# Weight steps rounded and split two at a time, with the ring sizes and the stage schedule moved around them

## Chip, cores and metric

The kernel runs on one core of a Trainium2 chip. The metric is the device time of one execution in microseconds. The engines are TensorE (PE in the profile, its weight loads are PEld), VectorE (DVE), ScalarE (ACT), GpSimd (POOL) and SyncE (SP), which here only issues transfers.

## What is computed

One layer over 128 nodes of 768 features, in float32. `_L0_gnn_ref` is a graph attention network of two layers (8 heads, then one), `_L0_mix_ref` a linear attention with 12 heads, `_L0_ffn_ref` a small feed-forward net with 48 hidden units:

```python
xn = _layernorm(x, axis=-1)
x = x + _L0_gnn_ref(xn, W1, a_src1, a_dst1, b1, W2, a_src2, a_dst2, b2, edge_index) \
      + _L0_mix_ref(xn[None], qkv_w, qkv_b, proj_w, proj_b, proj_mat)[0]
x = x + _L0_ffn_ref(_layernorm(x, axis=-1)[None], in_weight, in_bias, out_weight)[0]
```

One graph layer is this; the edges are 4096 pairs of nodes:

```python
h = (x @ W).reshape(n, H, C)
e = leaky_relu(alpha_s[src] + alpha_d[dst], 0.2)
e = exp(e - segment_max(e, dst)[dst])
alpha = e / (segment_sum(e, dst)[dst] + EPS)
out = segment_sum(h[src] * alpha, dst) + b
```

## The kernel before

Nearly all the bytes are weights: 120 tiles of 128 x 768 float32 (384 KB each), called steps. The order of the steps is `GROUPS`: head 0 (steps 0 to 5), q, k, v (6 to 23), heads 1 to 7 (24 to 65), layer 2 (66 to 113), output projection (114 to 119). SP loads weight `u` into ring `raw` of `RAW` places.

A step on PE is one of two kinds. A whole step (listed in `WHOLE`) multiplies the float32 weights as they are, 4 matmul instructions. A split step uses the faster rounded type: ACT rounds the weight into `w_hi` (line 326), DVE subtracts to get the remainder `w_lo` (line 498), and PE makes three products of rounded parts (line 714, 6 matmuls). `w_hi` and `w_lo` are rings of `PARTS` places. A place of `raw` is free when the remainder is done (split) or when PE is done (whole).

All five engines run a written-out order. PE, ACT and DVE each loop over the same iteration number `i` = 0 to 119. In iteration `i` PE computes step `i` and then its stages for `i`; ACT does its stages for `i` and then rounds weight `i + LEAD_HI` (6 ahead); DVE does its stages for `i` and then the remainder of weight `i + LEAD_LO` (5 ahead).

The stages are the attention of each head. `BESIDE_AT` says how many steps behind the head's last step each one stands (`HEAD_AT` for head 0, `TAIL_AT` for layer 2). In order: take (ACT copies h), scores (DVE, two dot products, line 525), row (PE, line 739), add_scores (ACT, line 355), maximum (DVE), exponent (ACT), normalise (DVE), scale_att (ACT), turn_att (PE, 744), turned_att (ACT), aggregate (PE, line 752, into the PSUM tile `wk`), add_b1 (ACT, six instructions, line 379, frees `wk`), elu_exp (ACT), elu (DVE), hidden_hi (ACT, line 391), hidden_lo (DVE, line 562). Where stages of several heads fall on one iteration, the earlier head comes first.

The linear attention is done for six pairs of its heads, starting at `PAIR_STARTS`: pair_features (PE, line 762, into `wk`) and features (DVE, line 570, frees `wk`) at the start, pair_products (PE, 776) three steps on, keep_att (ACT, 396) two on, pair_num (PE, 785) and divide (DVE, 575) five on. Its result `ao` is turned on PE (`AO_TURN`), rounded by ACT (`AO_HI`) and split by DVE (`AO_LO`). Every user of `wk` waits until the user before it has let it go (`take_wk`).

Apart from weights SP loads the attention vectors of each head (`vecs`, 768 KB, read by scores), and once b1, pm and the bias rows (`smalls`).

Of the kernel before, what the change touches and what calls it, by code (L numbers as in the profile page):

```python
# [5 lines left out]
ALU = mybir.AluOpType  # L6
# [37 lines left out]
RAW = 12  # L44
PARTS = 7
# [9 lines left out]
NTH_SPLIT = [s for s in range(len(STEPS)) if SPLIT[s]]  # L55

# [8 lines left out]
HEAD_AT = dict(zip(STAGES, (1, 8, 12, 12, 12, 13, 13, 14, 16, 15, 17, 18, 19, 20, 22, 25)))  # L65
BESIDE_AT = dict(zip(STAGES, (1, 2, 5, 4, 5, 6, 6, 7, 9, 8, 10, 10, 13, 14, 16, 19)))
# [20 lines left out]
COUNT_AT, COUNTED_AT = 4, 9  # L87
SMALLS_AFTER, VECS_AFTER, FIRST_VECS_AFTER = 8, 14, 14
# [8 lines left out]
def build_gps_layer(nc, x, src, dst, w1, w2, qkv, proj, vectors, b1, rows, pm, w_in, b_in, w_out, out):  # L97
    ctx = ExitStack()
    with ctx:
# [93 lines left out]
        x_landed, edges_landed, small_landed, ffn_landed = sem("x_landed"), sem("edges_landed"), sem("small_landed"), sem("ffn_landed")  # L193
# [27 lines left out]
        SMALLS = 5  # L221
# [26 lines left out]
        def _(sp):  # L248
            sp.dma_start(x_sb[0:P // 2, :], x[0:P // 2, :]).then_inc(x_landed, 16)
            sp.dma_start(ends[:, 0, :], src).then_inc(edges_landed, 16)  # L250
            smalls = [(b1_sb[:, :, :], b1), (pm_sb[0:MD, :], pm), (pm_sb[MD:P, :], pm),
                      (row_sb[0:ROWS, :], rows), (row_sb[LOW:LOW + ROWS, :], rows)]
            ffn_arrays = [(w_in_sb[:, :, :], w_in), (b_in_sb[:, :], b_in), (w_out_sb[0:HID, :], w_out)]
            for u in range(LOADS):
                if u >= RAW:
# [17 lines left out]
                if u == SMALLS_AFTER:  # L273
                    sp.wait_ge(rows_clear, 1)
# [16 lines left out]
        def _(pool):  # L291
# [11 lines left out]
            pool.wait_ge(ident_ready, 1)
            for r in range(4):
                nc.gpsimd.tensor_scalar(pick[:, r, :], ones[:, :], ident[:, r:r + 1], ident[:, LOW + r:LOW + r + 1],
                                        ALU.mult, ALU.add).then_inc(pick_ready, 1)
            pool.wait_ge(pick_ready, 4)

            nc.gpsimd.tensor_scalar(pick[:, 3, :], pick[:, 3, :].bitcast(F32), ident[:, ROWS - 1:ROWS],
                                    ident[:, LOW + ROWS - 1:LOW + ROWS], ALU.add, ALU.add).then_inc(pick_ready, 1)  # L310
# [572 lines left out]
```

## Time and profile before

| what | value |
|---|---|
| median of 3 runs | 192.69 us (192.67 to 192.77) |
| profiled execution | 191.55 us, of which the span is 189.8 us |
| granted TensorE clock | 0.998 of full speed |
| busy: PE, PEld, DVE, ACT, POOL | 93%, 85%, 84%, 73%, 4% |
| moved by DMA | 55.75 MB, mean 294 GB/s |

The profile is of one execution. The span runs from the first recorded work to the last; the execution's own time is 1.75 us longer. Times in a timeline count from the span's start. In brackets behind an instruction stands how long its engine had been idle and what ended that.

### The profile page before, as it was taken

What the parts mean: (1) busy time and instruction counts of PE and PEld (TensorE: products, weight loads), DVE (VectorE), ACT (ScalarE), POOL (GpSimd) and SP (SyncE); (2) the same over time, 40 slices, a digit from 0 to 9 for tenths busy, and PEclk for the clock granted to TensorE, in tenths of its full rate; (3) what the DMA queues carried; (4) which work ended last, traced back from release to release, by engine and by line L of the source; (5) the groups of instructions that cost most, each with busy time, mean ns of one, the idle gap of its engine ahead of it and who ended that gap; (6) DMA issues with size and microseconds to landing.
All of it is one profiled execution on the core that took longest, in us unless ns stands there. A gap on an engine that the chain in (4) does not pass through costs nothing.

```text
span 189.8 us, 3073 instructions
## 1 busy us (share of the span) xinstructions
PE 177.3 (93%) x1069; PEld 161.6 (85%) x1069; DVE 159.6 (84%) x267; ACT 139.3 (73%) x245; POOL 7.4 (4%) x20
## 2 busy tenths in 40 slices
PE   6699989999999999999999979779999999999973
PEld 6558989997979888889888979569999999999841
DVE  0799989977889879799999995999899997997252
ACT  3256969899265696969889799589999875784440
POOL 8500000000000000000000000000000000000010
PEclk9999999999999999999999999999999999999999
DMA  5999999999959999798969779099999999900002
GB/s 136 348 389 355 407 401 401 401 398 405 368 205 280 374 294 339 230 325 276 348 234 317 300 227 401 35 303 398 352 400 401 401 403 401 385 27 0 0 0 83
DMA packets 19922, 55.75 MB, mean 294 GB/s; under 512 B 2698, under 2 KB 3082, under 8 KB 19908
## 3 DMA queue, kind: packets, MB, share of 16 engines
q1 hardware_dynamic: 19684, 55.36, 80.2%
q10 hardware_dynamic: 224, 0.21, 0.4%
q8 instruction: 8, 0.13, 0.3%
q14 instruction: 6, 0.05, 0.1%
HBM read 55.17 MB, written 0.39 MB: 293 GB/s over the span
## 4 chain that ended last, share of the span: by engine, by line
PE 75%; DMA 8%; DVE 7%; ACT 6%; issue 2%; POOL 0%; DVEq 0%; ACTq 0%
PE acc L714 57%; DMA raw<-in_qkv_dram 6%; PE wk L752 4%; PE wk L762 3%; PE small L776 3%; DMA x_sb<-in_x_dram 2%; ACT w_hi L326 2%; DVE w_lo L498 2%; PE small L785 1%; DVE dump L525 1%; PE plane L739 1%; PE wk L631 1%; ACT yt L379 1%; PE small L831 1%; PE small L810 1%
## 5 line engine op out<-in xcount | busy, mean ns | idle before, releaser
L498 DVE TENSOR_TENSOR w_lo<-raw,w_hi 128x768 fp32r<-128x768 f32 x108 | 98.6, 953 | 6.8 <-ACT w_hi L326 6.2
L326 ACT CAST w_hi<-raw 128x768 fp32r<-128x768 f32 x108 | 87.5, 846 | 11.3 <-PE acc L714 5.8
L714 PE MATMUL acc<-w_hi,xT_hi 128*128 128x384 f32 x108 | 30.5, 363 | 0.0
L714 PE MATMUL acc<-w_lo,xT_hi 128*128 128x384 f32 x108 | 27.6, 336 | 0.0
L714 PE MATMUL acc<-w_hi,xT_lo 128*128 128x384 f32 x108 | 27.6, 335 | 0.0
L714 PE MATMUL acc<-w_hi,hid_hi 128*128 128x384 f32 x96 | 25.1, 342 | 0.5 <-DVE w_lo L498 0.4
L714 PE MATMUL acc<-w_lo,hid_hi 128*128 128x384 f32 x96 | 24.4, 335 | 0.0
L714 PE MATMUL acc<-w_hi,hid_lo 128*128 128x384 f32 x96 | 24.4, 335 | 0.0
L714 PEld LDWEIGHTS acc<-w_hi,xT_hi 128*128 128x128 f32 x108 | 18.0, 190 | 2.2 <-issue 1.3
L714 PEld LDWEIGHTS acc<-w_lo,xT_hi 128*128 128x128 f32 x108 | 19.5, 188 | 0.0
L714 PEld LDWEIGHTS acc<-w_hi,xT_lo 128*128 128x128 f32 x108 | 19.5, 188 | 0.0
L525 DVE CUSTOM_DVE_ANT_0 dump<-h,vecs 128x768 f32<-128x768 f32 x18 | 17.2, 956 | 1.4 <-ACT h L348 1.0
L714 PEld LDWEIGHTS acc<-w_hi,hid_hi 128*128 128x128 f32 x96 | 16.8, 189 | 1.1 <-issue 1.1
L714 PEld LDWEIGHTS acc<-w_lo,hid_hi 128*128 128x128 f32 x96 | 17.4, 188 | 0.0
L714 PEld LDWEIGHTS acc<-w_hi,hid_lo 128*128 128x128 f32 x96 | 17.3, 188 | 0.0
L714 PE MATMUL acc<-raw,xT 128*128 128x384 f32 x48 | 17.0, 490 | 0.0
L379 ACT ACTIVATE yt<-wk,b_sb 128x128 f32<-128x128 f32 x48 | 13.2, 373 | 2.0 <-PE wk L752 2.0
L714 PEld LDWEIGHTS acc<-raw,xT 128*128 128x128 f32 x48 | 8.7, 190 | 4.6 <-issue 0.3
L752 PE MATMUL wk<-attT,h 128*128 128x128 f32 x96 | 12.0, 275 | 0.0
L752 PEld LDWEIGHTS wk<-attT,h 128*128 128x128 f32 x96 | 11.8, 191 | 0.0
L391 ACT ACTIVATE hid_hi<-hf,columns 128x768 fp32r<-128x768 f32 x8 | 7.6, 944 | 2.1 <-DVE hf L556 2.0
L348 ACT COPY h<-acc 128x768 f32<-128x768 f32 x9 | 7.3, 808 | 1.2 <-PE acc L714 1.2
(112 smaller groups left out, 189.4 us busy)
## 6 DMA issues: line engine op xcount, KB each, us to landing
raw<-in_w_dram SPq DMA_DIRECT2D x96, 384.0 KB, 7.1
raw<-in_qkv_dram SPq DMA_DIRECT2D x18, 384.0 KB, 9.9
vecs<-in_vectors_dram SPq DMA_DIRECT2D x9, 768.0 KB, 4.7
raw<-in_proj_dram SPq DMA_DIRECT2D x6, 384.0 KB, 7.3
out_dram<-yt SPq DMA_DIRECT2D x1, 256.0 KB, 2.0
x_sb<-in_x_dram SPq DMA_DIRECT2D x1, 192.0 KB, 3.2
x_sb<-in_x_dram ACTq DMA_DIRECT2D x1, 192.0 KB, 4.1
w_in_sb<-in_w_in_dram SPq DMA_DIRECT2D x1, 144.0 KB, 7.4
```

The source lines that it names most:

```text
L326: nc.scalar.copy(w_hi[:, n % PARTS, :], raw_of(s)).then_inc(hi_done, 1)
L348: nc.scalar.copy(halves(h[:, c % 2, :]), blocks(acc[g % 2])).then_inc(h_ready, 1)
L379: last = nc.scalar.activation(yt[:, t * P:(t + 1) * P], block(wk, t), ACT.Identity, bias=b1_sb[:, c, t:t + 1], scale=1.0)
L391: nc.scalar.activation(hid_hi[:, c * TB:(c + 1) * TB, :].rearrange("p t n -> p (t n)"), hf[:, :], ACT.Identity, bias=minus_one[:, 0:1], sc ...
L498: nc.vector.tensor_tensor(w_lo[:, n % PARTS, :], raw_of(s), w_hi[:, n % PARTS, :].bitcast(F32), ALU.subtract).then_inc(lo_done, 1)
L525: return nc.vector.tensor_tensor_reduce(out=dump[:, :], in0=h[:, c % 2, :], in1=vecs[:, a, :], scale=1.0, scalar=0.0, op0=ALU.mult, op1=AL ...
L631: last = nc.tensor.transpose(block(wk, t), tile[:, t * P:(t + 1) * P], ident[:, :])
L714: last = nc.tensor.matmul(bank[:, a, 0:HALF], left, right[:, a * HALF:(a + 1) * HALF], start=opens and k == 0, stop=closes and k == len(pa ...
L739: nc.tensor.matmul(plane[:, 0:P], alpha[:, 0:1].broadcast_to([P, P]), ident[:, :], start=True, stop=True).then_inc(row_psum, 1)
L752: last = nc.tensor.matmul(block(wk, t), h[:, c % 2, cols], attT[:, :], start=True, stop=True)
L762: last = nc.tensor.matmul(wk[:, h, m * MF:(m + 1) * MF], pm_sb[rows_, m * P:(m + 1) * P], qkT[rows_, t, :, :].rearrange("p a n -> p (a n)" ...
L776: last = nc.tensor.matmul(small[:, h * P:(h + 1) * P], feats[:, h, k_at:k_at + P], feats[:, h, q_at:q_at + P], start=(m == 0), stop=(m == 1))
```

## The change

Two neighbouring split steps are rounded in one ACT instruction and get their remainders in one DVE instruction (`RUNS`, 53 runs of two steps each). A run is made in the iteration in which its second step was due. `lo_done` and `hi_done` count runs. The ring `raw` shrinks from 12 to 10 places, those of `w_hi` and `w_lo` grow from 7 to 8. Whole steps are 14 where there were 12, other ones.

Head stages from row on move 2 steps back (head 0: 5 steps, scores too), the pairs 3 steps, the output turn from step 65 to 74. The vectors of head 0 are loaded behind weight 18 instead of 14, pm and b1 behind 20 instead of 8, the two edge arrays behind weights 0 and 1. x comes in two column halves instead of two row halves, with a semaphore each. Clearing and the `pick` masks move from POOL to DVE's start. The scaling of b1 and pm leaves `counts` (iteration 9) for `scaled` (iteration 18).

```diff
-RAW = 12
-PARTS = 7
+RAW = 10
+PARTS = 8
-WHOLE = (0, 1, 2, 3, 4, 27, 33, 38, 43, 48, 53, 58)
+WHOLE = (0, 1, 2, 3, 4, 5, 38, 39, 46, 47, 54, 55, 62, 63)
+def runs_of_two():
+    runs, n = [], 0
+    while n < len(NTH_SPLIT):
+        s = NTH_SPLIT[n]
+        two = n + 1 < len(NTH_SPLIT) and NTH_SPLIT[n + 1] == s + 1 and n % PARTS != PARTS - 1 and s % RAW != RAW - 1
+        runs.append((s, 2 if two else 1))
+        n += runs[-1][1]
+    return runs
-HEAD_AT = dict(zip(STAGES, (1, 8, 12, 12, 12, 13, 13, 14, 16, 15, 17, 18, 19, 20, 22, 25)))
-BESIDE_AT = dict(zip(STAGES, (1, 2, 5, 4, 5, 6, 6, 7, 9, 8, 10, 10, 13, 14, 16, 19)))
+HEAD_AT = dict(zip(STAGES, (1, 13, 17, 17, 17, 18, 18, 19, 21, 20, 22, 23, 24, 25, 27, 30)))
+BESIDE_AT = dict(zip(STAGES, (1, 2, 7, 6, 7, 8, 8, 9, 11, 10, 12, 12, 15, 16, 18, 21)))
-PAIR_STARTS = (27, 33, 41, 47, 53, 59)
+PAIR_STARTS = (30, 36, 44, 50, 56, 62)
-AO_TURN, AO_HI, AO_LO = (PAIR_STARTS[-1] + k for k in (6, 7, 6))
+AO_TURN, AO_HI, AO_LO = (PAIR_STARTS[-1] + k for k in (12, 13, 14))
-COUNT_AT, COUNTED_AT = 4, 9
-SMALLS_AFTER, VECS_AFTER, FIRST_VECS_AFTER = 8, 14, 14
+COUNT_AT, COUNTED_AT, SCALED_AT = 4, 9, 18
+ROWS_AFTER, SMALLS_AFTER, VECS_AFTER, FIRST_VECS_AFTER = 8, 20, 14, 18
...
-            sp.dma_start(x_sb[0:P // 2, :], x[0:P // 2, :]).then_inc(x_landed, 16)
+            sp.dma_start(x_sb[:, 0:HALF], x[:, 0:HALF]).then_inc(x_landed, 16)
-                        sp.wait_ge(lo_done, SPLITS_BY[split[-1]])
+                        sp.wait_ge(lo_done, RUN_OF[split[-1]] + 1)
...
-            def split_hi(s):
+            def round_run(r):
+                s, k = RUNS[r]
                 n = SPLITS_BY[s] - 1
-                wait_raw(act, s)
-                if n >= PARTS:
-                    act.wait_ge(step_done, NTH_SPLIT[n - PARTS] + 1)
-                nc.scalar.copy(w_hi[:, n % PARTS, :], raw_of(s)).then_inc(hi_done, 1)
+                for t in range(s, s + k):
+                    wait_raw(act, t)
+                if n + k > PARTS:
+                    act.wait_ge(step_done, NTH_SPLIT[n + k - 1 - PARTS] + 1)
+                nc.scalar.copy(w_hi[:, n % PARTS:n % PARTS + k, :], raw[:, s % RAW:s % RAW + k, 0, :]).then_inc(hi_done, 1)
-            act.dma_start(x_sb[P // 2:P, :], x[P // 2:P, :]).then_inc(x_landed, 16)
+            act.dma_start(x_sb[:, HALF:D], x[:, HALF:D]).then_inc(x_landed_2, 16)
-                if i + LEAD_HI < len(STEPS) and SPLIT[i + LEAD_HI]:
-                    split_hi(i + LEAD_HI)
+                if i + LEAD_HI in RUN_ENDING:
+                    round_run(RUN_ENDING[i + LEAD_HI])
...
+            nc.vector.memset(row_sb[:, :], 0.0).then_inc(rows_clear, 1)
+            nc.vector.memset(w_out_sb[:, :], 0.0).then_inc(ffn_clear, 1)
+            nc.vector.memset(f_hid[:, :], 0.0).then_inc(ffn_clear, 1)
+            for r in range(4):
+                nc.vector.tensor_scalar(pick[:, r, :], ones[:, :], ident[:, r:r + 1], ident[:, LOW + r:LOW + r + 1],
+                                        ALU.mult, ALU.add).then_inc(pick_ready, 1)
+            def scaled():
+                dve.wait_ge(small_landed, 16 * SMALLS)
+                nc.vector.tensor_scalar(b1_sb[:, :, :], b1_sb[:, :, :], 1.0, None, ALU.add).then_inc(bias_ready, 1)
+                nc.vector.tensor_scalar(pm_sb[:, :], pm_sb[:, :], float(MF) ** -0.5, None, ALU.mult)
+            def remainder_run(r):
+                s, k = RUNS[r]
                 n = SPLITS_BY[s] - 1
-                dve.wait_ge(hi_done, n + 1)
-                nc.vector.tensor_tensor(w_lo[:, n % PARTS, :], raw_of(s), w_hi[:, n % PARTS, :].bitcast(F32),
+                at = slice(n % PARTS, n % PARTS + k)
+                dve.wait_ge(hi_done, r + 1)
+                nc.vector.tensor_tensor(w_lo[:, at, :], raw[:, s % RAW:s % RAW + k, 0, :], w_hi[:, at, :].bitcast(F32),
                                         ALU.subtract).then_inc(lo_done, 1)
-                if i + LEAD_LO < len(STEPS) and SPLIT[i + LEAD_LO]:
-                    split_lo(i + LEAD_LO)
+                if i + LEAD_LO in RUN_ENDING:
+                    remainder_run(RUN_ENDING[i + LEAD_LO])
...
-                    pe.wait_ge(lo_done, n + 1)
+                    pe.wait_ge(lo_done, RUN_OF[s] + 1)
```

## Rows read from the trace of the kernel before

**Rows 1.** The page, busy us of each engine with its share.

```profile
PE 177.3 (93%) x1069; PEld 161.6 (85%) x1069; DVE 159.6 (84%) x267; ACT 139.3 (73%) x245; POOL 7.4 (4%) x20
```

**Rows 2.** Timeline of PEld: start, length, instruction, idle before it.

```profile
27.63 0.64 PEld L631 LDWEIGHTS wk<-ident,qk 128*128 128x128 f32 x6 [0.84 <-ACT qk L416]
...
112.98 0.64 PEld L631 LDWEIGHTS wk<-ident,scratch 128*128 128x128 f32 x6 [1.28 <-DVE scratch L576]
...
121.73 0.30 PEld L739 LDWEIGHTS plane<-ident,alpha 128*128 128x128 f32 x2 [1.54 <-DVE alpha L525]
...
123.67 0.30 PEld L714 LDWEIGHTS acc<-w_hi,hid_hi 128*128 128x128 f32 x2 [0.72 <-issue]
...
128.17 0.14 PEld L744 LDWEIGHTS plane<-ident,att 128*128 128x128 f32 x1 [1.40 <-ACT att L364]
```

**Rows 3.** Chain that ended last, heads: start, length, what.

```profile
84.35 0.89 PE small L776 x8
85.24 1.04 PE acc L714 x6
86.28 1.34 PE wk L752 x12
...
88.67 0.22 PE plane L739 x2
88.89 0.39 PE small L785 x4
89.28 1.34 PE acc L714 x4
90.63 1.06 PE wk L762 x8
```

**Rows 4.** Timeline of ACT over the same stages, one head on.

```profile
96.06 0.37 ACT L396 COPY pair_att<-small 128x256 f32<-128x256 f32 x1 [0.63 <-PE small L776]
96.33 1.57 ACT L326 CAST w_hi<-raw 128x768 fp32r<-128x768 f32 x2
97.80 0.94 ACT L391 ACTIVATE hid_hi<-hf,columns 128x768 fp32r<-128x768 f32 x1
98.64 1.64 ACT L379 ACTIVATE yt<-wk,b_sb 128x128 f32<-128x128 f32 x6
100.14 0.40 ACT L355 ACTIVATE score<-plane,alpha 128x128 f32<-128x128 f32 x1
100.39 0.87 ACT L326 CAST w_hi<-raw 128x768 fp32r<-128x768 f32 x1
```

**Rows 5.** Timeline of DVE, from divide to the end of scores.

```profile
101.12 0.17 DVE L575 RECIPROCAL mrec<-small 128x2 f32<-128x2 f32 x1
...
101.52 0.95 DVE L498 TENSOR_TENSOR w_lo<-raw,w_hi 128x768 fp32r<-128x768 f32 x1
102.39 0.28 DVE L547 CUSTOM_DVE_ANT_0 score<-expo,count 128x128 f32<-128x128 f32 x1
...
102.80 1.23 DVE L570 TENSOR_SCALAR scratch<-wk 128x1024 f32<-128x1024 f32 x1
...
107.41 0.95 DVE L525 CUSTOM_DVE_ANT_0 dump<-h,vecs 128x768 f32<-128x768 f32 x1
...
109.29 0.95 DVE L498 TENSOR_TENSOR w_lo<-raw,w_hi 128x768 fp32r<-128x768 f32 x1
```

**Rows 6.** Start: DMA issues (us to landing), then a group of instructions.

```profile
raw<-in_w_dram SPq DMA_DIRECT2D x96, 384.0 KB, 7.1
...
x_sb<-in_x_dram SPq DMA_DIRECT2D x1, 192.0 KB, 3.2
x_sb<-in_x_dram ACTq DMA_DIRECT2D x1, 192.0 KB, 4.1
...
L305 POOL TENSOR_SCALAR pick<-ones,ident 128x128 fp32r<-128x128 f32 x4 | 1.7, 448 | 0.0
```

**Rows 7.** Timeline of ACT at weights 15 and 16.

```profile
25.07 1.81 ACT L326 CAST w_hi<-raw 128x768 fp32r<-128x768 f32 x2 [1.79 <-DMA raw<-in_qkv_dram]
```

More of the change, by code:

```diff
@@ L55 @@
 NTH_SPLIT = [s for s in range(len(STEPS)) if SPLIT[s]]
+def runs_of_two():
[6 more added lines that the diff above has]
+    return runs
+RUNS = runs_of_two()
+RUN_OF = {s + k: r for r, (s, n) in enumerate(RUNS) for k in range(n)}
+RUN_ENDING = {s + n - 1: r for r, (s, n) in enumerate(RUNS)}
 WARM_START, WARM_END = 13, 0
@@ L219, in build_gps_layer @@
         dve_chain = sem("dve_chain")
-        SMALLS = 5
+        SMALLS = 3
         ROWS, LOW = 5, 32
@@ L248, in _ @@
         def _(sp):
-            sp.dma_start(x_sb[0:P // 2, :], x[0:P // 2, :]).then_inc(x_landed, 16)
-            sp.dma_start(ends[:, 0, :], src).then_inc(edges_landed, 16)
-            smalls = [(b1_sb[:, :, :], b1), (pm_sb[0:MD, :], pm), (pm_sb[MD:P, :], pm),
-                      (row_sb[0:ROWS, :], rows), (row_sb[LOW:LOW + ROWS, :], rows)]
+            sp.dma_start(x_sb[:, 0:HALF], x[:, 0:HALF]).then_inc(x_landed, 16)
+            row_arrays = [(row_sb[0:ROWS, :], rows), (row_sb[LOW:LOW + ROWS, :], rows)]
+            smalls = [(pm_sb[0:MD, :], pm), (pm_sb[MD:P, :], pm), (b1_sb[:, :, :], b1)]
+            end_arrays = [(ends[:, 0, :], src), (ends[:, 1, :], dst)]
             ffn_arrays = [(w_in_sb[:, :, :], w_in), (b_in_sb[:, :], b_in), (w_out_sb[0:HID, :], w_out)]
@@ L268, in _ @@
                         sp.dma_start(raw_of(s), weight_view(u)[:, s % STEPS_PER_LOAD, :]).then_inc(first_landed[s], 16)
+                if u < 2:
+                    tile, where = end_arrays[u]
+                    sp.dma_start(tile, where).then_inc(edges_landed, 16)
+                if u == ROWS_AFTER:
+                    sp.wait_ge(rows_clear, 1)
+                    for tile, where in row_arrays:
+                        sp.dma_start(tile, where).then_inc(rows_landed, 16)
                 if u == FFN_LOADS_AT:
@@ L299, in _ @@
                                     base=0, pattern=[[-1, P]], channel_multiplier=1).then_inc(ident_ready, 1)
-            nc.gpsimd.memset(row_sb[:, :], 0.0).then_inc(rows_clear, 1)
             nc.gpsimd.iota(column[:, :, :], [[1, P], [0, HOT_PAIR]], base=0, channel_multiplier=0,
                            allow_small_or_imprecise_dtypes=True).then_inc(column_ready, 1)
[L303 to L310, printed above, removed]
             for n in range(2):
@@ L339, in _ @@
             for s in range(LEAD_HI):
-                if SPLIT[s]:
-                    split_hi(s)
+                if s in RUN_ENDING:
+                    round_run(RUN_ENDING[s])
             def take(c):
@@ L480, in hot_run @@
                                         ends_of_run.unsqueeze(2).broadcast_to(like), ALU.is_equal).then_inc(hot_ready, 1)
-            dve.wait_ge(x_landed, 32)
+            nc.vector.memset(row_sb[:, :], 0.0).then_inc(rows_clear, 1)
+            nc.vector.memset(w_out_sb[:, :], 0.0).then_inc(ffn_clear, 1)
+            nc.vector.memset(f_hid[:, :], 0.0).then_inc(ffn_clear, 1)
+            dve.wait_ge(const_ready, 4)
+            dve.wait_ge(ident_ready, 1)
+            for r in range(4):
+                nc.vector.tensor_scalar(pick[:, r, :], ones[:, :], ident[:, r:r + 1], ident[:, LOW + r:LOW + r + 1],
+                                        ALU.mult, ALU.add).then_inc(pick_ready, 1)
+            dve.wait_ge(pick_ready, 4)
+            nc.vector.tensor_scalar(pick[:, 3, :], pick[:, 3, :].bitcast(F32), ident[:, ROWS - 1:ROWS],
+                                    ident[:, LOW + ROWS - 1:LOW + ROWS], ALU.add, ALU.add).then_inc(pick_ready, 1)
+            dve.wait_ge(x_landed, 16)
             nc.vector.bn_stats(stats[:, 0, :], x_sb[:, 0:HALF])
+            dve.wait_ge(x_landed_2, 16)
             link(nc.vector.bn_stats(stats[:, 1, :], x_sb[:, HALF:D]))
@@ L503, in _ @@
             for s in range(LEAD_LO):
-                if SPLIT[s]:
-                    split_lo(s)
+                if s in RUN_ENDING:
+                    remainder_run(RUN_ENDING[s])
             def counts():
@@ L516, in low_rows @@
             def low_rows():
-                dve.wait_ge(small_landed, 16 * SMALLS)
+                dve.wait_ge(rows_landed, 32)
                 dve.wait_ge(row_hi_ready, 1)
@@ L586, in _ @@
                     counts()
+                if i == SCALED_AT:
+                    scaled()
                 if i == FIRST[G_V]:
```

11 lines of the change are left out of this document (3 added, 8 removed).

## The prediction

> **What bounds the kernel now.** I read the page first. TensorE (PE) is busy 93% of the span, VectorE (DVE) 84%, ScalarE (ACT) 73% [rows 1]. The reader is to see that PE is the engine that sets the end, so only its idle gaps and its own work can move the time. Next the gaps, from the timeline of PE's weight loads: one of 0.84 us at 27.63, where the turn of q waits for a copy on ACT, and four between 112.98 and 128.17, together 1.28+1.54+0.72+1.40 = 4.94 us, where the heads end and layer 2 begins [rows 2]. Elsewhere PE works back to back. Third the chain that ended last, for prices on PE: a split step 1.04 to 1.05, a whole step 1.34, an aggregate 1.34, features 1.06, products 0.89, num 0.39, row 0.22 [rows 3]; turn_att I take at 0.11, a sixth of the 0.64 that six turns take [rows 2]. Last the timelines of ACT and DVE, for their prices and for the order in which each works [rows 4, 5]. ACT and DVE take work in program order, so a wait in one stage holds every later rounding or remainder behind it.
>
> The gain that the change could have at most is all five gaps, 5.8 us, and about 0.5 at the start. What it may lose is set by how far DVE runs ahead of PE.
>
> **Prices of the change.** A remainder of two steps: alone 0.95, and each further one adds 0.87 (101.52 to 102.39, [rows 5]), so 1.74 with no saving. Twice 768 columns with the fixed part paid once is at least 0.95+0.80 less the overlap of 0.08, or 1.67. I take 1.70. A rounding of two: two in a row take 1.57 to the result [rows 4]; I take 1.50 and keep 1.43 to 1.57.
>
> The Trainium skill, Vector Engine (DVE) Microarchitecture Reference, section Measured stream behaviour on trn2, gives about 75 ns of fixed cost per Vector instruction and about 98 ns per ScalarE instruction. By it 53 merged pairs save an estimated 4.0 us of DVE and 5.2 us of ACT, which speaks for a gain.
>
> Two more whole steps cost PE 2 x (1.34 - 1.05) = 0.6 and spare ACT and DVE two instructions each.
>
> **Start.** x comes in column halves. The half on SP's queue lands 3.2 us after its issue at 0.8, the one on ACT's queue 4.1 after, at 4.9 [rows 6]. Today both statistics wait for the later one; afterwards only the second (about 0.5 long) is left behind it: -0.5. DVE now also makes row_sb, w_out_sb, f_hid and pick. At 0.28 for each of five 128x128 operations and at most 0.95 for each 768 columns [rows 5] that is some 3.5 us from 0.8 on, done at 4.3, hidden behind the half of x at 4.9. At POOL's price for a pick, 0.45 [rows 6], it would be 4.3 us or more and end after 5: then the start gains nothing. A gain is excluded beyond 0.5, as POOL's root waits for the variance alone in both.
>
> **Early loads.** Vectors (two weights' worth of bytes), b1 and pm move behind later weights. Weight 15 landed at 25.07, after ACT had waited 1.79 for it, and weight 16 at about 26.0 [rows 7]. With less ahead of it weight 15 comes some 2.3 earlier, ACT takes q in time, and the 0.84 gap goes. Ring of 10: weights 10 to 15 wait for whole steps 0 to 5 on PE, which finish before the queue runs dry, so it costs nothing here. The vectors of a head still wait on SP for the scores before, with the next weights behind them; those stand 9 or more steps ahead of PE, some 15 us in the heads, and land in 7 [rows 6], so nobody waits. But weight 21 has the same bytes ahead of it as before, and lands at about 26.0 + 5 x 0.97 = 30.9. A pair needs both: rounding to 32.4, remainder to 34.1, then head 0's scores (1.88) and the new `scaled` (0.4) at iteration 18 to 36.4, then the remainder of 22 and 23 to 38.1. PE would be there at about 37.2: +0.9. The same count at step 10 (row split, low_rows and pairs) gives +0.5. Early part: -0.5 -0.8 +0.5 +0.9 = +0.1; bounds -1.3 (neither stall) and +0.6 (nothing gained at the start).
>
> **The heads, where I expect the loss.** PE needs pair (s, s+1) from DVE iteration s-4, where one step was ready from iteration s-5: the look-ahead shrinks by a step. At the same time row and maximum move two steps back (5 to 7 behind the head's last step L), while scores stays at L+2, elu falls behind the next head's scores and features, and the pair starts 44, 50, 56, 62 put products at L+6, the same step as the previous head's aggregate, one before row. ACT reaches keep_att at L+5 and stands there until those products are done. Behind it in ACT's queue are hidden_hi, six add_b1, add_scores and then the next rounding. This makes a ring through three engines for steps 47, 53, 59, 65:
>
> - aggregate and products on PE: 1.34+0.89 = 2.23 [rows 3]
> - result to keep_att about 0.25, keep_att 0.27, hidden_hi 0.84, add_b1 1.50: 2.86 to the start of add_scores [rows 4]
> - to the rounding 0.25, rounding 1.50, 0.05: 1.80
> - remainder (L+11, L+12): 1.70
> - normalise 0.41, scores 1.88, divide 0.40: 2.70 [rows 5]
> - hidden_lo 0.87, features 1.23, 0.05: 2.15 [rows 5]
>
> and then the next aggregate, as wk is only free when features has been taken off it. Sum 13.4 us per head. PE's own work for these six steps: 4.0 beside the steps (0.22+0.39+1.06+0.11+1.34+0.89), with six split steps 10.3 (48 to 53), with two whole ones 10.9 (54 to 59, 60 to 65). Lost: 3.1+2.5+2.5 = 8.1 us. Before, the ring was open: products stood two steps and an aggregate ahead of row (keep_att starts at 96.06, add_scores at 100.14 with two roundings between, [rows 4]), elu stood ahead of scores [rows 5], and PE had no gap between 28 and 112 [rows 2].
>
> From the products of step 65 to aggregate 7 at step 77: add_scores of head 6 at 2.86; rounding, remainder (70, 71) 6.36; normalise, scores, divide 9.06; hidden_lo and remainder (72, 73) 11.63; elu 5, hidden_hi, add_b1 14.96; rounding, remainder (76, 77) 18.46; normalise, hidden_lo, remainder (78, 79) 21.44; elu 6 and ao_lo 23.27 (aggregate 7 must wait for ao_lo, which frees wk), aggregate 24.7. PE's own work: 12 x 1.05 + 4.4 (two rows, num, two turns of att, two aggregates, the output turn of 0.64) = 17.0. Lost 7.7. All in all 15.8 lost where 4.9 was: +10.9.
>
> **Tail.** The last pair (118, 119) comes behind head 8's scores in DVE: +0.2.
>
> **Sum.** 0.6 + 0.1 + 10.9 + 0.2 = +11.8 us. Span 189.8 to 201.6, profiled execution 191.55 to 203.3; the median of the runs shown stands 1.14 above the profiled one, 192.69, so about 204.4; I say 204.0, as the merged instructions are likelier a little cheaper than taken. Bounds of merged prices move the four rings by -0.4 to +0.6.
>
> **Rivals.**
> - The ring holds but with slack I did not see (products or add_b1 not late at two of the four heads): each ring that closes costs 2.5, the transition at least the 4.9 it costs today. Then 195 to 200. 20%.
> - Faster: ring not closed, because ACT gets to add_scores before row and DVE keeps its lead of 4 us. For it: DVE's sum over steps 6 to 119 falls by 108 x 0.87 - 53 x 1.70, 3.9 us, the output turn at step 74 no longer waits for the last divide (1.28), and row has two more steps behind scores (1.54). Then the gaps go: -5.8 -0.5 +0.6 and some 1.6 of stalls left, 188.6; range 187.5 to 192.3. It decides if DVE's features ends within the five steps that PE takes between row and aggregate (about 7 us); I count 8.5 even with add_scores in time. 17%. The rule of fixed costs, from the Trainium skill's page named above, points this way too.
> - The saved gaps and the new stalls cancel: 192.3 to 193.1. 4%.
> - Ring of 10 starves the weights in layer 2 on top of the main case: weights land 7.1 us after issue [rows 6], and from a freed pair of places to the time PE needs the pair there are about 9 steps less 3.3 us of rounding and remainder, some 6 us once the queue is behind. Against it: the transfers need 0.97 a step [rows 7], PE 1.05. Above 208: 4%.
>
> **How the numbers follow.** Main case 55%: 200 to 208. Its own range stands so; with the first rival 75% lies in 195 to 208, and no change (within 0.2%, 0.4 us, about what can be told from no change) adds 4, so I reach down to 191.5 to hold 8 in 10. Faster by over 0.2%: 0.17; within: 0.04; slower: 0.79.
>
> **What the profile would show.** Right: PE idle about 2.5 us before each of aggregates 3, 4 and 5 (waiting for DVE's features), DVE's busy share lower over the heads though its idle time waits for ACT's score or rounding, keep_att followed at once by hidden_hi and add_b1, the aggregate-to-aggregate spacing near 13.4 against 10.8. First statistics at 4.0, no gap before the turn of q. A remainder of two at 1.75 and a rounding near 1.5. Wrong: spacing of aggregates still 10.8, or DVE busy near 10 of 10. It would be wrong if ACT's keep_att were not held by products, or if the pair instructions took clearly less than twice a single.

## The result: 208 us, slower by 8%, and the profile after

| what | before | after |
|---|---|---|
| median | 192.68 us (191.68 to 192.77, 4 runs) | 207.91 us (207.46 to 210.44, 4 runs) |
| ratio | | 1.083, 95% interval 1.0735 to 1.0925 |
| profiled execution | 191.55 us, span 189.8 | 210.44 us, span 208.7 |
| granted TensorE clock there | 0.998 | 0.981 |

The profiled execution is the longest of the four; the other three have spans of 205.7 to 206.5 and clocks of 0.991 and 0.992. The direction and the ring in the heads came as predicted, the size did not: 204.0 was said, and the median stands 3.9 us above it, at the upper edge of the range (200 to 208 for the main case). The ratio, which is taken of the means, gives 208.7 on the 192.69 of the prediction, just beyond that edge.

The page after, busy time of each engine, answers to [rows 1]:

```profile
PE 185.5 (89%) x1065; PEld 164.6 (79%) x1065; DVE 157.4 (75%) x220; ACT 132.5 (63%) x190; POOL 3.4 (2%) x12
```

DVE and ACT do less than before and the kernel is slower: neither is overloaded, they wait. Four groups of the page, with the mean of one in ns and, last, the idle time just before them and what ended most of it (L525 is the remainder, L339 the rounding, L569 maximum, L408 keep_att):

```profile
L525 DVE TENSOR_TENSOR w_lo<-raw,w_hi 128x1536 fp32r<-128x1536 f32 x53 | 92.1, 1753 | 19.8 <-ACT w_hi L339 19.5
L339 ACT CAST w_hi<-raw 128x1536 fp32r<-128x1536 f32 x53 | 78.2, 1488 | 16.3 <-DMA raw<-in_qkv_dram 6.6
...
L569 DVE SCALAR_TENSOR_TENSOR expo<-score 128x128 f32<-128x128 f32 x9 | 2.6, 291 | 15.3 <-ACT score L367 15.3
L408 ACT COPY pair_att<-small 128x256 f32<-128x256 f32 x6 | 2.2, 373 | 17.9 <-PE small L808 17.9
```

keep_att waits 17.9 us for PE's products, DVE waits 19.5 us for ACT's roundings and 15.3 us for its scores. The gaps of PE, from the timeline of its weight loads (in brackets the idle time before the instruction), answer to [rows 2]:

```profile
17.39 0.30 PEld L746 LDWEIGHTS acc<-w_hi,xT_hi 128*128 128x128 f32 x2 [0.69 <-issue]
22.05 0.30 PEld L746 LDWEIGHTS acc<-w_hi,xT_hi 128*128 128x128 f32 x2 [0.52 <-DVE w_lo L525]
32.49 0.30 PEld L746 LDWEIGHTS acc<-w_hi,xT_hi 128*128 128x128 f32 x2 [0.77 <-issue]
38.86 0.30 PEld L746 LDWEIGHTS acc<-w_hi,xT_hi 128*128 128x128 f32 x2 [1.58 <-DVE w_lo L525]
...
91.94 2.64 PEld L784 LDWEIGHTS wk<-attT,h 128*128 128x128 f32 x12 [2.73 <-issue]
...
107.05 1.41 PEld L784 LDWEIGHTS wk<-attT,h 128*128 128x128 f32 x12 [2.15 <-issue]
...
120.70 1.42 PEld L784 LDWEIGHTS wk<-attT,h 128*128 128x128 f32 x12 [2.15 <-issue]
129.46 0.30 PEld L746 LDWEIGHTS acc<-w_hi,hid_hi 128*128 128x128 f32 x2 [1.70 <-DVE w_lo L525]
...
141.63 0.30 PEld L746 LDWEIGHTS acc<-w_hi,hid_hi 128*128 128x128 f32 x2 [1.54 <-DVE w_lo L525]
146.36 2.63 PEld L784 LDWEIGHTS wk<-attT,h 128*128 128x128 f32 x12 [2.54 <-issue]
154.20 0.30 PEld L746 LDWEIGHTS acc<-w_hi,hid_hi 128*128 128x128 f32 x2 [0.85 <-DVE w_lo L525]
...
164.33 0.30 PEld L746 LDWEIGHTS acc<-w_hi,hid_hi 128*128 128x128 f32 x2 [0.56 <-issue]
```

The gap before the turn of q is gone, as said. Aggregates 3, 4 and 5 (91.94, 107.05, 120.70) and 7 (146.36) now wait 2.15 to 2.73 us each. In between there are gaps the prediction did not have: four early ones (0.69+0.52+0.77+1.58 = 3.56) and a row of small ones behind aggregate 7.

The ring can be read off the chain that ended last, which runs once round it between two aggregates (answers to [rows 3 to 5]; start, length, what; short rows are left out; pair_att is keep_att, yt the six add_b1, dump the scores, scratch L600 the features):

```profile
107.08 1.58 PE wk L784 x12
108.66 0.91 PE small L808 x8
...
109.59 0.02 ACT pair_att L408
...
109.87 0.93 ACT hid_hi L403
...
111.19 1.15 ACT yt L391 x4
112.34 0.26 ACT score L367
112.60 1.37 ACT w_hi L339
113.99 1.76 DVE w_lo L525
115.75 0.20 DVE score L577
...
116.21 0.96 DVE dump L555
117.21 0.96 DVE dump L555
118.18 0.10 DVE mrec L605
...
118.51 0.95 DVE hid_lo L592
119.45 1.15 DVE scratch L600
...
120.74 1.58 PE wk L784 x12
```

Against the steps of the prediction: aggregate and products 2.49 (2.23 said), to the start of add_scores 2.77 (2.86), to the remainder 1.65 (1.80), remainder 1.76 (1.70), normalise, scores and divide 2.76 (2.70), hidden_lo and features to the aggregate 2.23 (2.15). Sum 13.66 where 13.4 was said.

The ScalarE timeline has both laps of keep_att, 13.66 apart, each time idle for over 5 us before it, answering to 0.63 in [rows 4]:

```profile
95.93 0.37 ACT L408 COPY pair_att<-small 128x256 f32<-128x256 f32 x1 [5.78 <-PE small L808]
...
109.59 0.37 ACT L408 COPY pair_att<-small 128x256 f32<-128x256 f32 x1 [5.11 <-PE small L808]
```

**Where the 18.9 us of span went.** The starts of the aggregates in both traces cut the span into stretches. Predicted is what the prediction's terms give for the same stretch.

| stretch | before | after | more | predicted more |
|---|---|---|---|---|
| start to aggregate 2 (step 45, now 47) | 75.30 | 78.39 | 3.1 | 1.6 |
| aggregate 2 to 3 | 10.82 | 13.58 | 2.8 | 2.6 |
| 3 to 4 | 10.81 | 15.11 | 4.3 | 2.6 |
| 4 to 5 | 10.81 | 13.66 | 2.85 | 2.6 |
| 5 to 7 | 21.67 | 25.65 | 4.0 | 3.9 |
| 7 to the turn of hf, near the end (two steps fewer now) | 51.67 | 53.60 | 1.9 | -1.9 |

So the three stretches of rings and the one of 5 to 7 are right within 0.3 us but for 3 to 4. The miss sits in the start, in 3 to 4, and behind aggregate 7. (The right column adds up to 11.4, 0.4 less than the sum on record, as it counts spacings, not idle time.)

In 3 to 4 and behind aggregate 7 a part is the clock. (A stretch varies between executions too: the kernel of the clock experiment below, the same as this one up to aggregate 2, reaches it at 77.69 in place of 78.39, and the one with keep_att a step later at 77.47.) The stretches around two aggregates, with busy time of PE, PEld, DVE, ACT, POOL (instructions in brackets), and the granted clock as the third number from the right:

```profile
91.90:95.00 3.10, 3.03 (x14) 3.06 (x15) 2.45 (x2) 0.00 (x0) 0.00 (x0) 0.50 0.64 239
95.00:100.00 5.00, 5.00 (x28) 3.82 (x26) 0.59 (x3) 4.07 (x10) 0.00 (x0) 1.00 0.31 80
...
146.30:149.40 3.10, 3.01 (x13) 3.04 (x14) 1.60 (x1) 0.12 (x2) 0.00 (x0) 0.50 0.86 312
```

At 0.50, 1.2 GHz, aggregate 3 and 7 took 2.90 us each and the others 1.34 to 1.58; both came directly behind a wait of PE of over 2.5 us.

### The profile page after: what moved, and what is told of

Same layout as the page of the kernel before. It is cut to its first block, busy times and chain, and to the rows that moved or that the text cites. A ratio compares the mean times of both kernels' runs of the same rounds, so it can differ in the third digit from the quotient of the medians.

```text
span 208.7 us, 2908 instructions
## 1 busy us (share of the span) xinstructions
PE 185.5 (89%) x1065; PEld 164.6 (79%) x1065; DVE 157.4 (75%) x220; ACT 132.5 (63%) x190; POOL 3.4 (2%) x12
## 4 chain that ended last, share of the span: by engine, by line
PE 37%; DVE 26%; ACT 16%; issue 8%; DMA 7%; SPq 4%; DVEq 0%; ACTq 0%
PE acc L746 25%; DVE w_lo L525 10%; DMA raw<-in_qkv_dram 7%; ACT w_hi L339 7%; PE wk L784 6%; DVE dump L555 5%; ACT yt L391 5%; DVE hid_lo L592 3%; PE small L808 2%; SPq L282 2%; DVE scratch L600 2%; DVE hf L586 2%; ACT hid_hi L403 2%; PE wk L794 1%; SPq L299 1%
## 5 line engine op out<-in xcount | busy, mean ns | idle before, releaser
L525 DVE TENSOR_TENSOR w_lo<-raw,w_hi 128x1536 fp32r<-128x1536 f32 x53 | 92.1, 1753 | 19.8 <-ACT w_hi L339 19.5
L339 ACT CAST w_hi<-raw 128x1536 fp32r<-128x1536 f32 x53 | 78.2, 1488 | 16.3 <-DMA raw<-in_qkv_dram 6.6
L746 PE MATMUL acc<-w_hi,xT_hi 128*128 128x384 f32 x104 | 29.5, 364 | 2.5 <-DVE w_lo L525 2.3
L746 PE MATMUL acc<-w_hi,hid_hi 128*128 128x384 f32 x96 | 26.4, 356 | 4.9 <-DVE w_lo L525 4.7
L784 PE MATMUL wk<-attT,h 128*128 128x128 f32 x96 | 15.0, 316 | 8.4 <-DVE scratch L600 6.2
L784 PEld LDWEIGHTS wk<-attT,h 128*128 128x128 f32 x96 | 14.0, 226 | 9.8 <-issue 9.6
L746 PE MATMUL acc<-raw,xT 128*128 128x384 f32 x56 | 19.7, 491 | 0.0
L746 PEld LDWEIGHTS acc<-raw,xT 128*128 128x128 f32 x56 | 10.0, 190 | 5.6 <-issue 0.5
L569 DVE SCALAR_TENSOR_TENSOR expo<-score 128x128 f32<-128x128 f32 x9 | 2.6, 291 | 15.3 <-ACT score L367 15.3
L408 ACT COPY pair_att<-small 128x256 f32<-128x256 f32 x6 | 2.2, 373 | 17.9 <-PE small L808 17.9
```

Source lines behind the costliest of these rows:

```text
L339: nc.scalar.copy(w_hi[:, n % PARTS:n % PARTS + k, :], raw[:, s % RAW:s % RAW + k, 0, :]).then_inc(hi_done, 1)
L525: nc.vector.tensor_tensor(w_lo[:, at, :], raw[:, s % RAW:s % RAW + k, 0, :], w_hi[:, at, :].bitcast(F32), ALU.subtract).then_inc(lo_done, 1)
L746: last = nc.tensor.matmul(bank[:, a, 0:HALF], left, right[:, a * HALF:(a + 1) * HALF], start=opens and k == 0, stop=closes and k == len(pa ...
L784: last = nc.tensor.matmul(block(wk, t), h[:, c % 2, cols], attT[:, :], start=True, stop=True)
```

## The experiments

The kernel before ran on the same chip beside each; its medians lay between 192.1 and 192.4 us. Ratios are against it.

### The stage places alone

Theory: the places of the stages close the ring, whatever the size of the instructions. The kernel before, with nothing but this:

```diff
-HEAD_AT = dict(zip(STAGES, (1, 8, 12, 12, 12, 13, 13, 14, 16, 15, 17, 18, 19, 20, 22, 25)))
-BESIDE_AT = dict(zip(STAGES, (1, 2, 5, 4, 5, 6, 6, 7, 9, 8, 10, 10, 13, 14, 16, 19)))
+HEAD_AT = dict(zip(STAGES, (1, 13, 17, 17, 17, 18, 18, 19, 21, 20, 22, 23, 24, 25, 27, 30)))
+BESIDE_AT = dict(zip(STAGES, (1, 2, 7, 6, 7, 8, 8, 9, 11, 10, 12, 12, 15, 16, 18, 21)))
-PAIR_STARTS = (27, 33, 41, 47, 53, 59)
+PAIR_STARTS = (30, 36, 44, 50, 56, 62)
-AO_TURN, AO_HI, AO_LO = (PAIR_STARTS[-1] + k for k in (6, 7, 6))
+AO_TURN, AO_HI, AO_LO = (PAIR_STARTS[-1] + k for k in (12, 13, 14))
```

> The kernel before with the changed places of head stages, pairs of the linear attention and output turn, and nothing else: single roundings and remainders, old rings, old whole steps, old loads. Ring theory: the ring closes without pairs too, shorter by one rounding of 0.65 us, so aggregates about 12.8 us apart and 200 to 204. Rival (pairs of steps are the cause): 191 to 194.

Measured: 208.95 us (207.65 to 211.59), ratio 1.0844 (1.0795 to 1.0894), more than was expected. Aggregates 3 and 4 of this kernel in the timeline of weight loads (its profiled execution, at 211.59 and a mean clock of 0.958, is the longest of the four, but between these two aggregates the granted clock was 1.00):

```profile
91.74 1.41 PEld L752 LDWEIGHTS wk<-attT,h 128*128 128x128 f32 x12 [3.04 <-issue]
105.70 1.47 PEld L752 LDWEIGHTS wk<-attT,h 128*128 128x128 f32 x12 [3.00 <-issue]
```

They stand 13.96 apart where 12.8 was expected, and ACT waits 23.7 us in keep_att for products. So the places alone are enough to cost all that the change costs, and the ring is no shorter with single instructions. Its chain shows why. From add_scores to normalise it takes 2.75 us where the pairs take 3.41, but between divide and hidden_lo there now stands a remainder, which the pairs do not have at that place:

```profile
102.64 0.95 DVE w_lo L498
103.59 0.87 DVE hid_lo L562
```

The reverse is the changed kernel with the diff above undone, pairs and all the rest kept:

> The changed kernel with the places of all head stages, of the linear attention's pairs and of the output turn as they were before; pairs of steps, ring sizes, whole steps and the early loads stay changed. Ring theory: the ring is open, aggregates 10.8 us apart, 190 to 195. Rival (pairs of steps and the smaller ring are the cause): 204 or more.

Measured: 195.52 us (195.34 to 196.57), ratio 1.018 (1.0144 to 1.0216). No aggregate in the heads waits. 12.4 us of the loss are gone with the places, 3.1 are left beside the 192.4 of the kernel before, just above the 190 to 195 that was expected.

### One half of the ring at a time

keep_att stands in ACT's queue ahead of hidden_hi and add_b1, and is one link. The theory is that a second branch of nearly the same length runs beside it. On the changed kernel keep_att goes one step later:

```diff
-PAIR_AT = dict(zip("pair_features features pair_products keep_att pair_num divide".split(), (0, 0, 3, 2, 5, 5)))
+PAIR_AT = dict(zip("pair_features features pair_products keep_att pair_num divide".split(), (0, 0, 3, 3, 5, 5)))
```

> The changed kernel with keep_att one iteration later on ScalarE, behind add_scores instead of ahead of it. Theory (a ring of waits over PE, ScalarE and VectorE): the ring has two branches of nearly the same length from the end of features to add_scores: by aggregate, products, keep_att, hidden_hi, add_b1 5.1 us, and by remainder, elu, hidden_hi, add_b1 5.1 us. Cutting the first alone gives only the first head back: 1 to 2 us faster than the changed kernel, 206 to 207, aggregates still some 13 us apart. If keep_att in front of add_scores were the whole cause, as the prediction's text puts it, aggregates would be 11 to 12 us apart and the time 199 to 202. Rival (pairs and the ring of 10 places are the cause, the stages not): no change, 208.

Measured: 205.36 us (204.99 to 205.68), ratio 1.068 (1.0651 to 1.0708). Of the timeline of weight loads:

```profile
89.92 1.41 PEld L784 LDWEIGHTS wk<-attT,h 128*128 128x128 f32 x12 [2.03 <-issue]
...
102.72 1.42 PEld L784 LDWEIGHTS wk<-attT,h 128*128 128x128 f32 x12 [1.79 <-issue]
...
108.23 0.52 PEld L817 LDWEIGHTS small<-scratch,pair_att 128*128 128x128 f32 x4 [1.00 <-ACT pair_att L408]
...
116.29 1.42 PEld L784 LDWEIGHTS wk<-attT,h 128*128 128x128 f32 x12 [1.62 <-issue]
```

This is a little faster than the 206 to 207 expected. Aggregates 3 and 4 are 12.8 apart in place of 13.66 or more, and ACT now waits 14.4 us in all for hf, DVE's elu, ahead of hidden_hi: keep_att was a link, with a second branch (elu, hidden_hi, add_b1, add_scores) beside it, some 0.8 us shorter in this lap. The next lap is 13.57, as long as in the changed kernel; in it PE waits 1.00 us for the keep_att that now comes late. So the edit takes one link away and shows others.

Next, only the pairs and the output turn back at their old places, the head stages as changed:

```diff
-PAIR_STARTS = (30, 36, 44, 50, 56, 62)
+PAIR_STARTS = (27, 33, 41, 47, 53, 59)
-AO_TURN, AO_HI, AO_LO = (PAIR_STARTS[-1] + k for k in (12, 13, 14))
+AO_TURN, AO_HI, AO_LO = (PAIR_STARTS[-1] + k for k in (6, 7, 6))
```

> The changed kernel with only the places of the linear attention's pairs and of the output turn as before; head stages stay changed. Ring theory: features, divide and the wait of aggregate for features leave the ring, what stays is add_scores, rounding 1.8, remainder 1.7, normalise and scores 2.3, hidden_lo 0.9, remainder 1.7, elu to add_scores 3.3, in all 11.7 us against PE's 10.8: about 1 us lost per head, 195 to 200. Rival (pairs of steps and ring of 10): 205 or more.

Measured: 220.48 us (219.46 to 220.71), ratio 1.1456 (1.1419 to 1.1494). The expectation was wrong by 20 us. Of its waits (total, count, longest) and of its weight loads:

```profile
ACT score L367 <- PE plane L771: 21.1, 8, 4.5
PE wk L794 <- ACT yt L391: 11.7, 5, 3.1
```

```profile
103.98 0.73 PEld L794 LDWEIGHTS wk<-scratch,pm_sb 64*128 64x128 f32 x8 [2.66 <-ACT yt L391]
```

The pair features now stand right behind an aggregate of the same iteration, and both use `wk`. PE must stand until ACT's six add_b1 have emptied it, and only then comes row, for which ACT's add_scores waits: another ring, through `wk`. What had been overlooked is who else uses the tile.

The last of these moves the stages of heads 1 to 7 from scores on by the same two steps, scores included, and the pairs by 2 where the change has 3. The output turn stays at step 74, and head 0 stays as changed.

```diff
-BESIDE_AT = dict(zip(STAGES, (1, 2, 7, 6, 7, 8, 8, 9, 11, 10, 12, 12, 15, 16, 18, 21)))
+BESIDE_AT = dict(zip(STAGES, (1, 4, 7, 6, 7, 8, 8, 9, 11, 10, 12, 12, 15, 16, 18, 21)))
-PAIR_STARTS = (30, 36, 44, 50, 56, 62)
+PAIR_STARTS = (29, 35, 43, 49, 55, 61)
-AO_TURN, AO_HI, AO_LO = (PAIR_STARTS[-1] + k for k in (12, 13, 14))
+AO_TURN, AO_HI, AO_LO = (PAIR_STARTS[-1] + k for k in (13, 14, 15))
```

> The changed kernel with the move of the head stages made whole: scores two steps later too (4 behind the head's last step), and the linear attention's pairs two steps later than before (29, 35, 43, 49, 55, 61) instead of three, so that every stage has the neighbours it had before. Theory (what closes the ring is that row and maximum moved while scores stayed, and that features then stands behind both, one step short of the aggregate): the ring is open, 193 to 197, like the kernel with the old places (195.5). Rival (any stage that comes two steps later costs, as the output turn and layer 2 are reached with less in hand): 203 or more.

Measured: 196.31 us (195.78 to 196.81), ratio 1.0224 (1.0199 to 1.0248). Aggregates 3 and 4 of this kernel, 11.02 apart and without an idle time before them:

```profile
90.52 1.48 PEld L784 LDWEIGHTS wk<-attT,h 128*128 128x128 f32 x12
...
101.54 1.48 PEld L784 LDWEIGHTS wk<-attT,h 128*128 128x128 f32 x12
```

That the stages stand two steps later costs little or nothing (196.31 against 195.52 at the old places; the intervals of the ratios overlap); that they moved against each other costs 11.6 us (207.91 to 196.31).

### Pairs against singles

One line makes all instructions single again; ring of 10, 8 places, 14 whole steps, loads and start stay. Once at the old places (the kernel of 195.52), once at the new ones (the changed kernel); a third has pairs at the old places up to step 65 only.

```diff
-        two = n + 1 < len(NTH_SPLIT) and NTH_SPLIT[n + 1] == s + 1 and n % PARTS != PARTS - 1 and s % RAW != RAW - 1
+        two = False and n + 1 < len(NTH_SPLIT) and NTH_SPLIT[n + 1] == s + 1 and n % PARTS != PARTS - 1 and s % RAW != RAW - 1
```

Old places, singles:

> The kernel with the old places of the stages (195.5) and single roundings and remainders, everything else of the change kept (ring of 10, 8 places for parts, 14 whole steps, early loads, start). If the pairs of steps cost the 3 us that are left over there: 191.5 to 193. If the other whole steps, the ring of 10 and the later loads cost them: 195 to 196.5.

New places, singles:

> The changed kernel with single roundings and remainders, all else of the change kept, the new places of stages too. With old places pairs cost 4.8 us, and with old rings, single steps and new places the time was 209. If both costs simply add: 203. If the ring of waits sets the time, and it is 0.6 us shorter per head with single steps but gains nothing elsewhere: 204 to 207.

Old places, pairs in the heads only (`two = s < 66 and ...`):

> Old places of stages, pairs of steps up to step 65 only, single steps in layer 2 and after; rest as in the change. With pairs throughout it was 195.5, with single steps throughout 190.7. The trace with pairs has 2.4 us of TensorE waits before step 66 and 9 us from there on, where singles have 0.4 and 5.1. If the pairs cost where these waits are, about 4 of the 4.8 us in layer 2: 191.5 to 193. If the layer's waits are only the heads' delay come late: 194 to 195.5.

| | pairs | singles |
|---|---|---|
| old places | 195.52, ratio 1.018 (1.0144 to 1.0216) | 190.73, ratio 0.9939 (0.9915 to 0.9962) |
| new places | 207.91, ratio 1.083 (1.0735 to 1.0925) | 208.25, ratio 1.0802 (1.0743 to 1.0861) |

Pairs in the heads only: 192.22 us (191.6 to 192.87), ratio 1.0 (0.9979 to 1.002). The singles at the old places came out a little below the 191.5 to 193 expected. So there pairs cost 4.8 us (4.6 by the ratios): 1.5 up to step 65 and 3.3 in layer 2.

At the new places the two medians can't be told apart, so the two costs don't add; 204 to 207 had been expected of the singles, and they missed it. The same time is made up of different parts, though. The starts of the aggregates in the two profiled executions:

| stretch, new places | pairs | singles |
|---|---|---|
| start to aggregate 2 | 78.39 | 76.37 |
| aggregate 2 to 3 | 13.58 | 13.00 |
| 3 to 4 | 15.11 | 16.31 |
| 4 to 5 | 13.66 | 15.76 |
| 5 to 7 | 25.65 | 25.54 |
| 7 to the turn of hf | 53.60 | 50.94 |

Outside the ring pairs cost here too: 2.0 us up to aggregate 2 and 2.7 behind aggregate 7. Singles lose it again in two laps, partly by the clock (granted 0.90 and 0.89 over these two laps, where pairs had 0.90 and 1.00; 0.965 to 0.981 over whole executions, where pairs had 0.981 to 0.992). At the full clock pairs cost 207.07 here (see the clock, below); what singles would cost no run shows.

At the old places the pairs did what they were made for. The busy lines of the page, first with singles, then with pairs:

```profile
PE 178.3 (95%) x1065; PEld 161.8 (86%) x1065; DVE 160.4 (85%) x273; ACT 138.4 (73%) x243; POOL 3.4 (2%) x12
```

```profile
PE 181.0 (93%) x1065; PEld 161.8 (84%) x1065; DVE 157.0 (81%) x220; ACT 132.1 (68%) x190; POOL 3.4 (2%) x12
```

3.4 us of DVE and 6.3 us of ACT are saved (the prediction's estimate from fixed costs was 4.0 and 5.2), and the kernel is 4.8 us slower. The weight loads of layer 2 with pairs show where:

```profile
137.06 0.30 PEld L746 LDWEIGHTS acc<-w_hi,hid_hi 128*128 128x128 f32 x2 [1.78 <-DVE w_lo L525]
139.60 0.30 PEld L746 LDWEIGHTS acc<-w_hi,hid_hi 128*128 128x128 f32 x2 [0.48 <-DVE w_lo L525]
142.20 0.30 PEld L746 LDWEIGHTS acc<-w_hi,hid_hi 128*128 128x128 f32 x2 [0.56 <-issue]
```

and with pairs only up to step 65, the one gap that is left in that stretch:

```profile
139.95 0.30 PEld L746 LDWEIGHTS acc<-w_hi,hid_hi 128*128 128x128 f32 x2 [0.33 <-issue]
```

Every second step PE waits (0.34 and 0.50 more behind the rows shown) for a remainder of two, whose first half a single remainder would have finished earlier. The smaller ring `raw` is not what holds it up: ACT's first wait for a weight in this layer ends at 147.26, behind these gaps, and in the changed kernel at 167.82, behind its last gap at 164.33.

### The start alone

The kernel before with only the start and the loads of the change: x in column halves, clearing and `pick` on DVE, pm and b1 behind weight 20, the edges behind 0 and 1, `scaled` at 18. Places, rings of 12 and 7, single instructions and the vectors behind 14 as before. Of the edit:

```diff
-            sp.dma_start(x_sb[0:P // 2, :], x[0:P // 2, :]).then_inc(x_landed, 16)
+            sp.dma_start(x_sb[:, 0:HALF], x[:, 0:HALF]).then_inc(x_landed, 16)
...
-SMALLS_AFTER, VECS_AFTER, FIRST_VECS_AFTER = 8, 14, 14
+ROWS_AFTER, SMALLS_AFTER, VECS_AFTER, FIRST_VECS_AFTER = 8, 20, 14, 14
```

> The kernel before with the changed start (x in column halves, clearing and masks on VectorE, edges behind the first weights) and the later loads of b1 and pm, nothing else. The changed kernel's first statistics came 1.1 us earlier. If the start is on the path that ends last: 191.0 to 191.8 against 192.4. If the weights, which do not come earlier, take the gain back (as ScalarE's wait of 5.0 us for weights 6 and 7 suggests): 192.2 to 192.8.

Measured: 190.99 us (190.3 to 192.37, 12 runs), ratio 0.9946 (0.9926 to 0.9966), so about 1.0 us gained. The kernel with singles at the old places has this and also the ring of 10, 8 places, 14 whole steps and the later vectors, and stands at 0.9939: these four together change nothing that can be told.

### The clock

On the changed kernel, PE does eight more 128x128 matmuls ahead of aggregates 3, 4, 5 and 7, in the time in which it waited; nothing uses their output.

```diff
+                if c in (3, 4, 5, 7):
+                    for _ in range(8):
+                        nc.tensor.matmul(plane[:, 2 * P:3 * P], ident[:, :], ones[:, :], start=True, stop=True)
```

> The changed kernel with 8 idle 128x128 products (some 1.8 us) put into TensorE's wait ahead of aggregates 3, 4, 5 and 7; they write to columns that nobody reads. In the changed kernel the granted clock was 0.50 for about 3 us behind the waits of 2.7 and 2.5 us. Theory (idle time ahead of an aggregate brings the clock down and so costs a second time): granted clock 0.998 or more, 1.5 to 3 us faster than the changed kernel, 205 to 206.5. Rival (the clock falls for another reason, or its stretches are hidden behind other waits): within 0.7 of 207.9.

Measured: 207.07 us (205.98 to 207.69), ratio 1.0778 (1.0747 to 1.0809), span of the profiled execution 205.0, clock 1.000. Its aggregates 3 and 4:

```profile
91.17 1.41 PEld L787 LDWEIGHTS wk<-attT,h 128*128 128x128 f32 x12 [0.75 <-DVE scratch L600]
...
104.77 1.42 PEld L787 LDWEIGHTS wk<-attT,h 128*128 128x128 f32 x12 [0.16 <-DVE scratch L600]
```

They are 13.6 apart, so that is the ring by itself at the full clock. All four executions were at 0.998 or more, where the changed kernel had 0.981 to 0.992, so filling the waits does keep the clock up. It gained less than the 1.5 to 3 us expected: the median is 0.8 lower (207.91 to 207.07), which the intervals of the two ratios don't tell from nothing. The two profiled executions are 3.7 us apart, not all of it by the clock (0.7 stands before aggregate 2, where both had 1.00).

### A version that beats both

Singles at the old places, with the output turn alone at its later place (steps 71 to 73), as [rows 2] has a gap of 1.28 before it:

```diff
-AO_TURN, AO_HI, AO_LO = (PAIR_STARTS[-1] + k for k in (6, 7, 6))
+AO_TURN, AO_HI, AO_LO = (PAIR_STARTS[-1] + k for k in (12, 13, 14))
```

> The kernel with old stage places and single steps (190.7) with one thing more: the output turn at step 71 instead of 65, its rounding and remainder at 72 and 73, between aggregates 6 and 7. Theory: TensorE's wait of 0.6 us for the last divide and VectorE's wait of some 2 us for the rounding of the turned output go, and with the latter part of the 4.1 us of waits for head 7's scores and softmax: 188 to 190, the fastest so far. Rival (VectorE has too much work between steps 54 and 72 anyway): 190.3 to 191.

Measured: 189.21 us (188.43 to 189.82, 5 runs), ratio 0.9843 (0.9816 to 0.987): 3.1 us under the kernel before, and 1.5 under the same kernel without this line. One of its weight loads:

```profile
127.58 1.42 PEld L784 LDWEIGHTS wk<-attT,h 128*128 128x128 f32 x12 [2.32 <-issue]
```

Of the gaps between 110 and 150 us, 5.1 in the same kernel without this line (0.62, 1.95, 0.71, 1.43, 0.35), 3.4 are left, 2.32 of it now before aggregate 7.

## Why the prediction was right in direction and short in size

**The step that failed** is the sum outside the ring of the heads. For the shorter lead of a pair it had +0.5 and +0.9 at steps 10 and 22, and behind step 78 nothing but +0.2. The runs show 1.5 us for pairs up to step 65, near what was said, and 3.3 in layer 2, where no reason was given for taking none. The clock it also put at nothing without a reason. The ring, its largest term, held. In detail:

- **What bounds the kernel** was right: PE is still the busiest (89%), and nearly all that changed the time were its gaps; beside them stand two aggregates at the half clock.
- **Prices of a pair** were near: 1.753 alone for the remainder and 1.67 to 1.68 to the start of the next instruction (1.70 said), 1.488 for the rounding (1.50 said). The bounds of -0.4 to +0.6 held.
- **Start**: the term of -0.5 was too small, and the exclusion of more was wrong. Both halves of x land 3.0 and 3.2 us after their issue, where the later one took 4.1 in [rows 6]; PE's first step begins at 7.48 instead of 8.90. The start alone is worth 1.0 us.
- **Early loads**: the 0.84 gap went, as said. The stalls early in the kernel were mis-sized against this trace: 3.56 us of gaps up to step 22 where +0.5 and +0.9 were said. With PE's start earlier by 1.4 the weights are no earlier (ACT waits 4.99 us for the first to round, until 14.01), so the gain at the start is handed back there. -1.4 -0.8 +3.6 = +1.4, where +0.1 was said, and past the bound of +0.6. This profiled execution is a bad one for it: in the run with keep_att later and in that of the clock, with the same start, the gaps come to 2.1 and 2.3, and with them the early part to about 0, as said. At the old places with pairs the gaps up to step 30 come to 1.0, with singles none of over 0.2 is left. The rest of the difference goes with the later stages of head 0; no run took these alone.
- **Ring in the heads**: right, in mechanism and size: 13.66 (13.6 at the full clock) where 13.4 was said, and ACT's keep_att held by the products, followed at once by hidden_hi and add_b1. The reason given beside it, "the look-ahead shrinks by a step", is not what closes it: with singles the ring closes too (13.96). It is what costs 4.8 us at the old places, where no ring is closed.
- **Products of 65 to aggregate 7**: 23.2 us (23.3 said).
- **After aggregate 7**: here a term was missing. The sum had nothing behind step 78 but +0.2. In fact the chain of ACT's add_b1, rounding, DVE's remainder and elu goes on to 164.4, with five gaps of 0.40 to 0.85, 2.8 us. The run with pairs at the old places has the same pattern of gaps in layer 2; the ones with singles, at the old places and at the new, have at most one, of 0.35. So this is the cost of pairs, 3.3 us at the old places, which the prediction had counted only at steps 10 and 22. That it is their shorter lead, and nothing else about them, is argued from the waits.
- **The clock**: missing too. Two aggregates of the profiled execution at 1.2 GHz, some 1.4 us longer each; 0.8 in the median, within the noise.
- **From the profiled execution to the median** the prediction added 1.14 for the kernel before. After, the profiled execution was above the median, by 2.5.

Together, on the 201.2 of the table's right column: 1.5 early, 0.5 for the longer laps, 2.3 behind aggregate 7, 0.8 clock, and 1.75 from span to time make 208.1, where 207.91 was measured. That is an account of the gaps, not a test of each, and that it closes to 0.2 is partly luck: by the same two runs the early 1.5 would be 0.6 to 0.8. Only the ring, the pairs in layer 2, the start and the clock have a run of their own.

**The rivals.** That the ring has slack (195 to 200) fell, and so did the ring staying open. Yet its argument, that DVE's sum falls, was true in the busy times; it was no argument about the time. The ring of 10 starving the weights fell: it costs nothing with singles, and with pairs the gaps of layer 2 come before ACT waits for any weight there.

What stays open: which of the two moves against each other (scores left at +2, or the pairs moved 3 instead of 2) closes the ring. The run that opened it undid both.

## What to carry to other kernels

Where engines work through written-out orders, the places of the stages against each other decide, not how late all of them stand: before one is moved, write down for each engine what stands ahead of what, follow the waits round until they come back to their start, and compare the length of that round with the bottleneck's own work in it. Do it for all shared tiles, as the round that opens may uncover the next. Merging two instructions saves their fixed cost and takes a step from the lead of whoever waits for them. Here the saving (3.4 and 6.3 us of engines that were not the bottleneck) bought nothing, and the lead cost 4.8 us.

## What the runs showed of the hardware

- A wait of PE can halve its granted clock for what comes next: waits of 2.73 and 2.54 us were each followed by an aggregate of 2.90 us at 0.50. It is no sure thing: behind the wait of 3.04 us in the run of the places alone the weight loads took 1.41 us and the clock stayed at 1.00; behind the one of 3.00 they took 1.47, and the clock fell only as the aggregate ended (0.50 from 107.1 to 110.2); behind the two waits of 2.15 us they took 1.41 and 1.42.
- A merged instruction over 1536 columns took 1753 ns on DVE and 1488 ns on ACT. Two singles in a row take 1.82 (0.87 + 0.95) and 1.57 from start to end in [rows 5, 4], and the busy time shows the saving of 3.4 us over 53 pairs (64 ns each) on DVE and of 6.3 us (119 ns each) on ACT. The Trainium skill, Vector Engine (DVE) Microarchitecture Reference, section Measured stream behaviour on trn2, has about 75 and 98 ns; the runs agree roughly.
- x in two column halves on two queues landed 3.0 and 3.2 us after issue, in two row halves 3.2 and 4.1. In the other runs it was 3.0 to 3.6 by columns, and 3.5 and 4.3 by rows in the run of the places alone. The edge arrays, which came behind x on both queues, moved behind the first weights in the same edit, so the split by columns is not shown to be the reason.
